# Top-16 search over pairs of keys with the first list left unsorted

**Trace summary.** The page is one execution under the profiler, slowest core; times in us unless marked ns, Lnnn a source line. Parts: engine busy times, 40 slices in busy tenths (PEclk is TensorE's granted clock), DMA queues, the critical chain, the costliest instruction groups (busy, mean ns, idle before and its releaser), DMA issues.

```text
span 899.7 us, 19525 instructions
## 1 busy us (share of the span) xinstructions
PE 823.3 (92%) x4403; PEld 590.5 (66%) x4467; DVE 709.7 (79%) x4193; ACT 707.7 (79%) x1239; POOL 379.7 (42%) x475
## 2 busy tenths in 40 slices
PE   5896889999749899999999999998999999999997
PEld 4332556656318577777777777676877777777776
DVE  3365666852165699999999999916999999999982
ACT  3785453545678899899889988879989988998886
POOL 0100014323023465565556555633555655555552
PEclk9998999999999899999999999999999999999999
DMA  7000000000000000000000000000000000000000
GB/s 208 1 0 0 0 1 0 0 1 0 0 0 2 0 4 5 3 3 6 3 3 3 6 3 4 7 5 0 5 5 3 6 3 3 3 6 3 3 7 7
DMA packets 13978, 7.25 MB, mean 8 GB/s; under 512 B 1372, under 2 KB 13808, under 8 KB 13936
## 3 DMA queue, kind: packets, MB, share of 16 engines
q1 hardware_dynamic: 13936, 6.78, 2.8%
HBM read 4.68 MB, written 2.10 MB: 8 GB/s over the span
## 4 chain that ended last, share of the span: by engine, by line
DVE 49%; PE 24%; issue 16%; ACT 6%; DVEq 2%; DMA 1%; SPq 1%; POOL 0%; ACTq 0%; POOLq 0%
DVE arena L1229 9%; PE ps L502 7%; DVE arena L1256 5%; DVE arena L1234 5%; DVE arena L1224 5%; DVE arena L1297 4%; DVE arena L1252 3%; PE ps L646 3%; DVE arena L1263 3%; DVE arena L1243 3%; PE ps L670 2%; PE ps L505 2%; PE ps L671 2%; PE ps L672 2%; DVE att_lo L1290 1%
## 5 line engine op out<-in xcount | busy, mean ns | idle before, releaser
L505 PE MATMUL ps<-ident,arena 128*128 128x128 f32 x1933 | 294.3, 275 | 9.3 <-DMA arena<-in_x 9.0
L955 ACT ACTIVATE arena<-ps,arena 128x512 bf16<-128x512 f32 x384 | 268.5, 700 | 19.9 <-PE ps L693 19.8
L505 PEld LDWEIGHTS ps<-ident,arena 128*128 128x128 f32 x1933 | 242.5, 142 | 57.5 <-issue 15.1
L962 ACT ACTIVATE arena<-ps,arena 128x512 f32<-128x512 f32 x384 | 270.6, 705 | 0.4 <-PE ps L699 0.3
L693 PE MATMUL ps<-sel,att_lo 128*128 128x512 f32 x384 | 199.1, 519 | 6.9 <-DVE att_lo L1290 3.4
L445 POOL TENSOR_TENSOR arena<-arena 128x512 f32<-128x512 f32 x64 | 82.0, 1281 | 206.5 <-DVE arena L1297 206.5
L436 POOL TENSOR_TENSOR arena<-arena 128x512 f32<-128x512 f32 x128 | 131.6, 1050 | 24.6 <-PE ps L505 20.3
L699 PE MATMUL ps<-arena,neg_ident 128*128 128x512 bf16 x320 | 122.2, 382 | 0.0
L1297 DVE SCALAR_TENSOR_TENSOR arena<-ps,arena 128x512 f32<-128x512 f32 x128 | 94.8, 740 | 28.2 <-PE ps L502 28.2
L693 PEld LDWEIGHTS ps<-sel,att_lo 128*128 128x128 f32 x384 | 73.2, 191 | 51.2 <-ACT arena L962 35.2
L1229 DVE MATCH_REPLACE8 arena<-arena 128x32 f32<-128x32 f32 x512 | 82.7, 172 | 0.0
(11 more groups left out here) (186 smaller groups left out, 1441.4 us busy)
## 6 DMA issues: line engine op xcount, KB each, us to landing
arena<-in_x SPq DMA_DIRECT2D x4, 512.0 KB, 6.2
out<-arena SPq DMA_DIRECT2D x32, 64.0 KB, 1.5
arena<-in_table_down SPq DMA_DIRECT2D x1, 512.0 KB
arena<-in_ffn_wq SPq DMA_DIRECT2D x1, 512.0 KB, 7.2
w<-in_W SPq DMA_DIRECT2D x2, 256.0 KB, 5.4
up<-in_table_up SPq DMA_DIRECT2D x1, 512.0 KB, 6.0
wsq<-in_squares SPq DMA_DIRECT2D x1, 320.0 KB
arena<-in_keys SPq DMA_DIRECT2D x2, 64.0 KB
```

What stands on the lines that cost most here:

```text
L505: return mm(dst, src, idn, is_transpose=True, start=start, stop=stop, skip_group_check=True)
L955: f(pen[n % 2], ps[:, n % RING, :], ACT.Relu, bias=cutb[q][:, h:h + 1], scale=-BIG).then_inc(S["a_pen"], 1)
L962: f(mexp[n % 2], ps[:, n % RING, :], ACT.Exp, bias=nbias[q][:, h:h + 1]).then_inc(S["a_exp"], 1)
```

**Timings so far.**

| | before |
|---|---|
| median of 3 runs | 900.52 us (899.59 to 901.85) |
| span of the profiled execution | 899.7 us |
| TensorE busy | 823.3 us (92%), 4403 matmuls |
| VectorE busy | 709.7 us (79%), 4193 instructions |
| ScalarE busy | 707.7 us (79%), 1239 instructions |
| GpSimd busy | 379.7 us (42%), 475 instructions |
| match-and-replace over 32 scores, L1229 | 512 instructions, 172 ns each |
| maximum over 32 scores, L1224 and L1234 | 512 each, 173 ns each |
| match-and-replace over 49 candidates, L1256 | 256 instructions, 191 ns each |
| mean granted TensorE clock from 390 us on | 1.00 of full speed, except 0.98 behind 880 us |

**Reference program.**

```python
sim = jnp.einsum('pbnhd,hkpd->pbnhk', q, keys)          # two lists of 32 per token and head
sx, ix = jax.lax.top_k(sim[0], 16)
sy, iy = jax.lax.top_k(sim[1], 16)
all_scores = (sx[..., :, None] + sy[..., None, :]).reshape(B, N, HEADS, 256)
all_indices = (ix[..., :, None] * 32 + iy[..., None, :]).reshape(B, N, HEADS, 256)
scores, pk = jax.lax.top_k(all_scores, 16)
indices = jnp.take_along_axis(all_indices, pk, axis=-1)
wd = table_down[indices]
wu = table_up[indices]
h = jnp.einsum('bnd,bnhkd->bnhk', xn, wd)
h = jax.nn.gelu(h, approximate=False) * jax.nn.softmax(scores, axis=-1)
out = jnp.einsum('bnhk,bnhkd->bnd', h, wu)
```

**Change tried.** The first list is no longer sorted to 16. All 32 sums of a first score with the best second score are candidates as they come; the further pairs take the 8 best of the first list and the second to 16th of the second list. Only the second list goes through the drop and the second maximum, 8 operations each where there were 16. There are 66 candidates where there were 49. The largest pair sum is now found by the search itself (`best[:, :, 0]`) and is no longer computed on its own, and the slack of the threshold comes from four dependent small operations where one stood.

```diff
--- before.py
+++ after.py
@@ -83,8 +83,8 @@
 
 
 
-PAIRS = [(0, 1, 1, 15), (1, 1, 0, 8), (2, 1, 0, 5), (3, 1, 0, 4), (4, 1, 0, 3), (5, 3, 0, 2), (8, 8, 0, 1)]
-NCAND = sum(na * nb for _, na, _, nb in PAIRS)
+PAIRS = [(0, 1, 1, 15), (1, 1, 1, 7), (2, 1, 1, 4), (3, 1, 1, 3), (4, 1, 1, 2), (5, 3, 1, 1)]
+NCAND = KEYS + sum(na * nb for _, na, _, nb in PAIRS)
 
 
 def comes(t):
@@ -225,14 +225,14 @@
         x2_tile = [wk(P) for _ in range(2)]
         sim = [wk(512).rearrange("p (h s k) -> p h s k", h=FH, s=2) for _ in range(2)]
         top = [wk(256).rearrange("p (h s k) -> p h s k", h=FH, s=2) for _ in range(2)]
-        rest = wk(512).rearrange("p (h s k) -> p h s k", h=FH, s=2)
+        rest = wk(FH * KEYS).rearrange("p (h k) -> p h k", h=FH)
         cand = wk(FH * NCAND).rearrange("p (h k) -> p h k", h=FH)
         cand2 = wk(FH * NCAND).rearrange("p (h k) -> p h k", h=FH)
         best = wk(FH * 16).rearrange("p (h k) -> p h k", h=FH)
         gap = wk(FH * 15).rearrange("p (h k) -> p h k", h=FH)
         egap = wk(FH * 15).rearrange("p (h k) -> p h k", h=FH)
-        smax, mag, zsum, lnz = (wk(FH) for _ in range(4))
-        mag2 = wk(FH * 2).rearrange("p (h s) -> p h s", h=FH)
+        smax = best[:, :, 0]
+        xlow, xmag, ymag, mag, zsum, lnz = (wk(FH) for _ in range(6))
         tau, cutb, nbias, xshift = ([wk(FH) for _ in range(2)] for _ in range(4))
         uv = wk(ND * 64).rearrange("p (h s k) -> p h s k", h=ND, s=2)
         euv = wk(ND * 64).rearrange("p (h s k) -> p h s k", h=ND, s=2)
@@ -1226,19 +1226,21 @@
 
             def drop8(t, q):
                 step.settle_apart(dve, passed)
-                halves(lambda h, s: v.match_replace(out=rest[:, h, s, :], in_to_replace=top[q][:, h, s, 0:8],
-                                                    in_values=sim[q][:, h, s, :], imm_value=LOWEST))
+                heads(lambda h: v.match_replace(out=rest[:, h, :], in_to_replace=top[q][:, h, 1, 0:8],
+                                                in_values=sim[q][:, h, 1, :], imm_value=LOWEST))
 
             def next8(t, q):
                 step.settle_apart(dve, passed)
-                halves(lambda h, s: v.max(top[q][:, h, s, 8:16], rest[:, h, s, :]))
+                heads(lambda h: v.max(top[q][:, h, 1, 8:16], rest[:, h, :]))
 
             def pair_sums(t, q):
                 step.settle(dve)
 
-                v.scalar_tensor_tensor(out=mag2, in0=top[q][:, :, :, 15], scalar=-1.0, in1=top[q][:, :, :, 0],
+                v.scalar_tensor_tensor(out=ymag, in0=top[q][:, :, 1, 15], scalar=-1.0, in1=top[q][:, :, 1, 0],
                                        op0=ALU.mult, op1=ALU.max)
-                at = 0
+                v.tensor_tensor(cand[:, :, 0:KEYS], sim[q][:, :, 0, :],
+                                top[q][:, :, 1, 0:1].broadcast_to([P, FH, KEYS]), ALU.add)
+                at = KEYS
                 for a0, na, b0, nb in PAIRS:
                     ins = v.tensor_tensor(
                         cand[:, :, at:at + na * nb].rearrange("p h (a b) -> p h a b", b=nb),
@@ -1257,18 +1259,22 @@
                                                 in_values=cand[:, h, :], imm_value=LOWEST))
 
             def pairs_next8(t, q):
+                step.settle_apart(dve, passed)
+                heads(lambda h: v.max(best[:, h, 8:16], cand2[:, h, :]))
+
+            def cuts(t, q):
+
                 step.settle(dve)
-                v.tensor_tensor(smax, top[q][:, :, 0, 0], top[q][:, :, 1, 0], ALU.add)
-                v.tensor_tensor(mag, mag2[:, :, 0], mag2[:, :, 1], ALU.add)
-                heads(lambda h: v.max(best[:, h, 8:16], cand2[:, h, :]))
-
-            def cuts(t, q):
-
+                step.mark(v.tensor_tensor(xlow, top[q][:, :, 1, 0], best[:, :, 15], ALU.subtract))
+                v.tensor_tensor(gap, best[:, :, 1:16], best[:, :, 0:1].broadcast_to([P, FH, 15]),
+                                ALU.subtract).then_inc(S["gap_ok"], 1)
                 step.settle(dve)
-                step.mark(v.scalar_tensor_tensor(out=tau[q], in0=mag, scalar=-SLACK, in1=best[:, :, 14],
+                step.mark(v.tensor_tensor(xmag, xlow, top[q][:, :, 0, 0], ALU.max))
+                step.settle(dve)
+                step.mark(v.tensor_tensor(mag, xmag, ymag, ALU.add))
+                step.settle(dve)
+                step.mark(v.scalar_tensor_tensor(out=tau[q], in0=mag, scalar=-SLACK, in1=best[:, :, 15],
                                                  op0=ALU.mult, op1=ALU.add))
-                v.tensor_tensor(gap, best[:, :, 0:15], smax.unsqueeze(2).broadcast_to([P, FH, 15]),
-                                ALU.subtract).then_inc(S["gap_ok"], 1)
                 step.settle(dve)
                 v.tensor_scalar(cutb[q], tau[q], BIG, None, ALU.mult).then_inc(S["tau_ok"], 1)
```

More of the change, by code:

```diff
@@ L1259, in pairs_next8 @@
             def pairs_next8(t, q):
-                step.settle(dve)
-                v.tensor_tensor(smax, top[q][:, :, 0, 0], top[q][:, :, 1, 0], ALU.add)
-                v.tensor_tensor(mag, mag2[:, :, 0], mag2[:, :, 1], ALU.add)
+                step.settle_apart(dve, passed)
                 heads(lambda h: v.max(best[:, h, 8:16], cand2[:, h, :]))
```

**Effect.** The kernel now needs 1.6% more time.

| | before | after |
|---|---|---|
| median | 900.97 us (899.59 to 901.85, 4 runs) | 915.77 us (915.01 to 916.52, 4 runs) |
| span of the profiled execution | 899.7 us | 914.7 us |
| VectorE instructions in the trace | 4193 | 3457 |
| VectorE busy | 709.7 us | 683.0 us |

The ratio is 1.0162 (95% interval 1.0148 to 1.0177): 1.6% slower, although VectorE has 26.7 us less to do.

What follows compares the result with a forecast made beforehand. VectorE was taken to bound the tile loop, with TensorE close behind; 0.75 us saved in each of 30 tiles gave 900.5 - 23 = 877.5 us. Predicted: 877 us, range 864 to 891.

Steps and rivals of the forecast that it cites:

- VectorE sets the pace: In the loop of 32 tiles, VectorE was said to be busy 17.71 us of one 17.78 us tile.
- TensorE's own work, at 16.9 us or more, is the next limit: Per tile: without its waits TensorE needs at least about 16.9 us, so VectorE's savings count only down to that.
- VectorE loses 1.15 us of work per tile, and TensorE lets 0.75 of it count: Per tile: VectorE loses 2.05 and gains 0.9 us, reaching 16.6 us; the period falls only 0.75 us.
- Halving the drop: On VectorE, per tile: eight fewer of sixteen load-and-replace pairs, 0.165 us each, save 1.3 us.
- halving the second maximum: On VectorE, per tile: eight fewer of sixteen maxima, which take 1.58 us, save about 0.75 us.
- The pair sums: On VectorE, per tile: 136 more elements written per partition, about 0.15 us added.
- The three passes over 66 candidates: On VectorE, per tile: 24 operations over 66 candidates instead of 49, 0.02 us more each, 0.45 us in all.
- The cut-off: On VectorE, per tile: two more dependent steps and one more small operation, net about 0.3 us added.
- 30 tiles times 0.75 us: Whole kernel: some 30 of the 32 tiles have this form and save 0.75 us each, 23 us together.
- A tile takes 17.0 to 17.1 us: Tile loop: the expected period after the change, 0.75 us less than before.
- The rest of the kernel is untouched: Outside the tile savings nothing was to change, so 900.5 - 23 = 877.5 us.
- The strongest way to a slower kernel: Cut-off's longer chain delays bias and mask for ScalarE's next tile, 0.3 us each, giving 910 us; slower had chance 0.03.

**Why the prediction was wrong.**

The cause of the measured 915.77 us, against 900.97 before, is where VectorE's two tile loops lie in its instruction stream. The change takes instructions out ahead of the loops and inside them, and so each loop (287 instructions of 64 bytes) came to touch four blocks of 8,192 bytes instead of three. At each jump back VectorE's instruction queue then brought five transfers of 8,192 bytes, and VectorE stood still. In the first group it did so twice, 2.70 us behind the branch and 1.74 us in the middle of the match-and-replace that begins a tile, in the pass that was looked at, and in the second group mostly once. A pass (two tiles) took 38.1 us in the first group and 36.6 in the second, and 34.1 where the loop touched three blocks. With 48 idle instructions ahead of the loops and nothing else changed, the new search took 885.06 us. With 32 of them the old search took 924.69 us.

Step by step:

- **VectorE sets the pace, and TensorE's own work, at 16.9 us or more, is the next limit.** The first half is right. The second did not come into play in a loop: with the loops out of the way of a boundary, the chain of waits between 400 and 434 us held 24.2 us of VectorE's operations, the issue time between them, and nothing of TensorE. Only with the loops written out did it run on TensorE there, at 16.88 us a tile. That this is so near 16.9 is luck: the 16.9 took a wait of 0.41 us off a busy time of 17.32 us, and busy time holds no waits. TensorE's busy time itself fell to 16.85 us for the same 111 matmuls.
- **VectorE loses 1.15 us of work per tile, and TensorE lets 0.75 of it count.** With the loops out of the way the size is met (17.04 us a tile, and 17.82 before), but by two misses that cancel. VectorE's own sequence became 0.78 us shorter, not 1.15, and all of it counted. The distances between starts, means of seven tiles each, tell where it went. Halving the drop saved 1.29 us (2.58 to 1.29) and halving the second maximum 0.74. The pair sums cost 0.42 us more (0.98 to 1.40), where 0.15 was expected. The three passes over 66 candidates cost 0.42 more, as expected (0.45). The cut-off, feared most, went from 0.45 to 1.14 us, but 0.28 us of small sums ahead of it are gone, so 0.41 where 0.3 was expected. The busy time fell by more, from 17.79 to 16.79 us, as the dependent small operations leave gaps between them.
- **30 tiles times 0.75 us.** The number is too large for the whole: the undisturbed changed kernel gained 16.2 us (901.23 to 885.06), not 23. Of the 24 tiles in the loops come 24 x 0.78 = 18.7 us. On balance the rest gave some 2.5 of them back. One known loss stands in the first tile of the second group. From the end of the second stretch of hidden values to the first normalised tile behind it were 36.7 us with the loops moved, and 34.1 before. TensorE's granted clock was at its lower level (1.2 GHz) for 3.4 us from 605.4 us on in it. The kernel before had the full 2.4 GHz there, and so had the changed kernel with its loops left where they were, which took 35.0 us.
- **A tile takes 17.0 to 17.1 us, and "The rest of the kernel is untouched".** This is the step that failed. In the changed kernel the first tile of a pass took 20.79 us and the second 17.29. The prediction counted the instructions' work and took for granted that they are there when the engine comes to them; the term for fetching them stood at nothing, without a reason. Two loops that no longer fit cost 30.7 us (915.77 - 885.06), nearly twice what the search saved (16.2 us). Between the two stretches of hidden values the first group took 305 us in the changed kernel, 285 with the loops moved and 294 before; from the second stretch to the end it was 293, 283 and 290 us.
- **The strongest way to a slower kernel.** It was sought in the work itself, the longer chain of the cut-off that holds ScalarE up, with 910 us. The side was right and the reason was not: the same chain ran in the 885 us kernel, where ScalarE waited for VectorE's normaliser only 0.6 us in seven tiles.

The signs were there to be read after the result, and in part before it. The list of waits names "issue", a wait for nothing that the profile shows, in front of an instruction that needs nothing new, at the top of every pass through the loop. The transfers of the queue that brings instructions grew from 27 to 75. And the chain of the kernel before, which runs on VectorE all through the tiles, meant that any standstill of VectorE would be paid in full.

The Trainium skill has this mechanism in "Runtime: NRT & Kernel Launch", section "Instruction fetch mechanics": most engines hold 32 KiB of instructions, prefetch is sequential, and a taken branch whose target is outside what is held stalls until that is fetched. The traces agree as far as they go: a loop that touched four blocks of 8,192 bytes, 32,768 bytes, was fetched anew on each pass, and one of three was not. The fifth transfer of a pass fits the block behind the loop, fetched ahead, taking the place of the loop's first; which block a transfer carries was not read, so this order of events is argued from the counts. The Trainium skill gives blocks of 16 KiB in the same section. Here every instruction transfer of VectorE in the tile loops had 8,192 bytes. The changed kernel's loops, of 18,368 bytes, touched two blocks of 16,384 counted from the start of the stream and were slow all the same; the old kernel's first loop, moved by ten instructions (640 bytes), would still touch two if the blocks began 8,192 bytes later, and was slow too (915.05 us). Only blocks of 8,192 fit both, and the measurement decides. The Trainium skill says there that kernels prefer full unrolling where possible; that held here, with 881.2 us.

**What to carry to other kernels.**

Before a change to a loop on the engine that sets the pace is priced, look where the loop lies in that engine's instruction stream and how many blocks it touches. Here loops of 18 to 21 KB were safe in three blocks of 8,192 bytes and cost 2.2 to 4.0 us more per pass in four; a few idle instructions ahead of the loop, or writing it out, put it right. And when a change that takes work away makes a kernel slower, compare the instruction queue's transfers and the waits on "issue" first: they tell a moved loop from worse work, and an A/B test of two versions without this look compares their places as much as their work.

**What the runs showed of the hardware.**

- Instructions of VectorE came in transfers of 8,192 bytes. Loops that touched three such blocks ran without transfers; with four, five transfers per pass and up to 2.7 us of standstill at a time. Blocks that follow one another were fetched without any wait (24 tiles written out, 16.88 us each).
- The boundaries on the chip seem to lie two or three instructions of 64 bytes ahead of those counted from the start of the assembled stream, by which loops were slow and which were not.
- In the changed kernel the granted clock of TensorE fell to 1.2 GHz twice inside the first group, for 3.4 us each at 377.1 and 414.7 us, each within 0.6 us of the end of a wait of 2.4 and 2.2 us for the late VectorE. In the loops of the kernel before and of the moved one it never did. Nor did it behind the other eight standstills at a jump in the changed kernel, or in the three other kernels with a slow loop, so what brought it down was not shown.
